# A graph network stack with its loads in another order, more warm-up products ahead of the first work, and new orders for all engines

**Profile.** How to read it: one execution, slowest core, us unless ns; L and a number is a source line. 1 busy time by engine, 2 the same in 40 slices (tenths; PEclk the granted TensorE clock), 3 DMA queues, 4 the chain that set the end, 5 groups by cost and what they waited for, 6 DMA issues and landing times.

```text
span 249.4 us, 5669 instructions; the slowest of 8 cores (247.6 to 249.4 us)
## 1 busy us (share of the span) xinstructions
PE 232.1 (93%) x1679; PEld 158.1 (63%) x1679; DVE 211.6 (85%) x726; ACT 205.2 (82%) x546; POOL 134.1 (54%) x157
## 2 busy tenths in 40 slices
...
GB/s 143 241 232 97 1 0 4 1 1 3 1 0 3 0 5 0 3 1 0 4 0 0 3 1 3 0 3 1 0 3 1 0 3 0 3 0 1 4 19 151
DMA packets 9952, 5.83 MB, mean 23 GB/s; under 512 B 321, under 2 KB 9793, under 8 KB 9922
## 3 DMA queue, kind: packets, MB, share of 16 engines
...
q10 hardware_dynamic: 2128, 1.05, 1.4%
...
HBM read 4.42 MB, written 1.05 MB: 22 GB/s over the span
## 4 chain that ended last, share of the span: by engine, by line
PE 69%; DVE 13%; ACT 10%; issue 5%; POOL 1%; DVEq 0%; POOLq 0%; ACTq 0%
PE banks L514 13%; PE banks L515 13%; PE banks L516 13%; PE banks L658 7%; ACT prob L923 5%; PE banks L647 4%; PE banks L766 3%; DVE logit L1325 3%; PE banks L753 3%; PE banks L526 2%; PE banks L732 2%; PE banks L700 2%; PE banks L590 1%; PE banks L535 1%; ACT prob L915 1%
## 5 line engine op out<-in xcount | busy, mean ns | idle before, releaser
L923 ACT ACTIVATE prob<-prob,negmax 128x128 f32<-128x128 f32 x128 | 49.3, 394 | 0.1
L1131 POOL TENSOR_TENSOR prob<-prob,rowinv 128x512 f32<-128x512 f32 x29 | 31.6, 1107 | 13.9 <-DVE rowinv L1349 13.9
L1179 POOL TENSOR_TENSOR hs_lo<-hs,hs_hi 128x512 f16<-128x512 f32 x14 | 16.6, 1185 | 34.7 <-ACT hs_hi L1046 23.0
L658 PE MATMUL banks<-u_t,probT 128*128 128x128 f32 x256 | 31.1, 276 | 0.5 <-DVE probT L1355 0.5
L658 PEld LDWEIGHTS banks<-u_t,probT 128*128 128x128 f32 x256 | 30.0, 192 | 1.5 <-DVE probT L1355 0.9
L1325 DVE CUSTOM_DVE_ANT_0 logit<-banks,l_mask_t 128x128 f32<-128x128 f32 x128 | 28.0, 283 | 0.0
L923 ACT ACTIVATION_READ_ACCUMULATOR prob<-prob,negmax 128x1 f32 x128 | 24.8, 194 | 0.0
L514 PE MATMUL banks<-agg_hi_t,wih_hi 128*128 128x512 f16 (+1 forms) x63 | 23.2, 369 | 1.1 <-DVE agg_lo_t L1442 1.1
L1249 DVE BATCH_NORM_STATS2 ln_stats_t<-xw 128x6 f32<-128x128 f32 x64 | 13.9, 279 | 11.5 <-DMA xw<-in_x 11.2
L515 PE MATMUL banks<-hs_lo,whh_hi 128*128 128x512 f16 (+1 forms) x63 | 23.2, 369 | 0.0
L514 PE MATMUL banks<-hs_hi,whh_hi 128*128 128x512 f16 (+1 forms) x63 | 23.2, 369 | 0.0
...
## 6 DMA issues: line engine op xcount, KB each, us to landing
...
```

Of the source, the lines that this page charges most:

```text
L658: last = mm(bank_of(st)[:, 0:D], probT[:, b % RPT, cols(h)], u_t[:, b % RU, cols(h)], start=(h == 0), stop=(h == HEADS - 1))
L923: a.activation(prob[:, b % RP, cols(h)], prob[:, b % RP, cols(h)], ACT.Exp, scale=sign, bias=negmax[:, b % RP, h:h + 1], accum_out=rowsum[ ...
L1131: p.tensor_tensor(four(prob[:, b % RP, c]), four(prob[:, b % RP, c]), rowinv[:, b % RP, 4 * half:4 * half + 4].unsqueeze(2) .broadcast_to( ...
L1179: p.tensor_tensor(hs_lo[:, g, :], hs[:, g, :], hs_hi[:, g, :], ALU.subtract)\
```

**Starting point.**

| what | value |
|---|---|
| time, median of 3 (lowest to highest) | 252.53 us (252.18 to 252.78) |
| profiled execution, its own time | 251.17 us |
| its span, on the slowest core (all cores) | 249.4 us (247.6 to 249.4) |
| busy: TensorE, VectorE, ScalarE, GpSimd | 232.1, 211.6, 205.2, 134.1 us |
| share of TensorE in the chain that ended last | 69% |
| longest waits of TensorE at one place | 1.5 us before the first transposes, 1.8 us before the last ones |

**Computes.**

```python
def reference(x, adj, nodemask, ...):          # x: 128 graphs x 128 nodes x 128 features
    h = jnp.maximum(_layernorm(x, axis=-1), 0.0)
    x = x + _L0_gnn_ref(h, adj, ...)   # 8 heads, masked softmax of q + k^T, leaky 0.01, attn @ (h @ fc_w), @ fp_w, sigmoid
    h = jnp.maximum(_layernorm(x, axis=-1), 0.0)
    x = x + _L1_gnn_ref(h, adj, ...)   # one head, leaky 0.2, masked softmax, attention @ (h @ W)
    h = jnp.maximum(_layernorm(x, axis=-1), 0.0)
    x = x + _L2_gnn_ref(h, adj, ...)   # ((1 + eps) h + adj @ h) @ W1 + b1, relu, @ W2 + b2
    h = jnp.maximum(_layernorm(x, axis=-1), 0.0)
    x = x + _L3_gnn_ref(h, adj, nodemask, ...)
    return x

def _L3_gnn_ref(x, adj, mask, weight, w_ih, w_hh, b_ih, b_hh):   # 5 layers of a GRU over the graph
    A = (adj != 0).astype(x.dtype)
    h = x
    for l in range(weight.shape[0]):
        m = jnp.einsum('bnd,de->bne', h, weight[l])
        agg = jnp.einsum('bij,bid->bjd', A, m)
        h = _gru_cell(agg, h, w_ih, w_hh, b_ih, b_hh)
    return h * mask[..., None]
```

**Change tried.** The order of the loads changes: the third group of x comes ahead of the weights, and the broadcast row b2 comes last of all. The list WARM_UP has four sets of products of zeros, 12, 5, 4 and 4, where it had 12 and 3; three sets now stand first in the tensor list, and the fourth near its end, where the second had stood in the middle. The fp16 identity is written in step PX, and the constants of PK:1, the keys of KB:0 and the first mask (AM:0) are written by VectorE. GpSimd gets a branch for PK, which no step of its list calls. All four lists are new. The diff is cut in the lists, of which only the first lines and the last one of the tensor list stand here.

```diff
@@ -69,7 +69,7 @@
     return sum(len(leaves(i)[1]) for i in range(k + 1)) - 1
 
 
-WARM_UP = (12,3)
+WARM_UP = (12,5,4,4)
 
 
 class Signal:
@@ -109,67 +109,66 @@
 ORDER = {
     "tensor": """
-        PH:0@0 PB@1 PQ@1 HT:0,0@0 PG:0@2 PG:1@3 KQ:0@1 PS@0 ADJ:0@4 PO@2 HT:0,1@3 S:0@6,7 U:0@2,5 S:1@0,1 PW:0@2
-        PW:1@5 S:2@6,7 ADJ:1@3 KQ:1@0 S:3@6,7 U:1@1,4 U:2@0,1 U:3@3,4 PT:0@2,6 O:0@2 PT:1@0,1 S:4@6,7 S:5@4,5 HT:0,2@1
-        O:1@0 S:6@6,7 U:4@2,4 PT:2@5,3 KQ:2@1 PT:3@4,2 ADJ:2@0 ADJ:3@5 S:7@6,7 O:2@3 O:3@1 PW:2@0 S:8@4,5 PW:3@3
-        PW:4@2 PT:4@1,6 PT:5@7,4 O:4@1 S:9@6,7 U:5@5,1 U:6@4,5 O:5@1 HT:1,0@3 U:7@4,0 PT:6@6,5 D1:0@3 HT:0,3@0
...
-        GI:19@2 GI:20@5 GU:19@3 GU:20@4 XT:2@5 XT:3@4 XT:4@5
+        PH:0@0 PH:1@1 PH:2@0 HT:0,0@1 PB@0 PQ@2 PG:0@3 PG:1@4 KQ:0@2 PO@5 U:0@4,2 S:0@0,1 HT:0,1@3 PS@4 S:1@6,7 PW:0@2
+        PW:1@5 PW:2@0 U:1@1,6 U:2@7,1 S:2@6,7 S:3@2,3 KQ:1@4 ADJ:0@6 HT:0,2@7 U:3@2,3 PW:3@1 PT:0@6,4 KQ:2@7 S:4@5,6
+        O:0@0 PT:1@1,4 S:5@5,6 PT:2@0,1 O:1@4 PW:4@2 S:6@0,1 PT:3@5,4 ADJ:1@6 ADJ:2@7 O:2@5 ADJ:3@0 O:3@1 U:4@4,1
+        U:5@5,0 S:7@6,7 PT:4@2,4 PT:5@5,1 U:6@3,2 S:8@4,5 U:7@6,2 HT:0,3@7 HT:1,0@0 O:4@1 O:5@4 V1:0@0 D1:0@3 PT:6@2,0
...
+        GH:20@1 GI:19@7 GI:20@2 GU:19@6 GU:20@3 XT:1@2 PH:3@7 XT:2@3 XT:3@2 XT:4@7
     "scalar": """
-        PX PK:0 PB PI PK:1 LA:0,0 PF HT:0,0 PQ PG:0 PG:1 KQ:0 LA:0,1 PS PL:0 PL:1 PO HT:0,1 U:0,0 U:0,1 LK:0 PW:0 PW:1
-        E:0 KQ:1 LK:1 LK:2 E:1 E:2 LA:0,2 U:3,1 E:3 LK:4 HT:0,2 E:4 PT:2,0 KQ:2 LK:5 LK:6 E:5 E:6 X1:0 PT:4,1 PW:2
-        PW:3 LK:8 E:7 E:8 HT:1,0 U:7,0 LA:0,3 LK:9 PW:4 E:9 HT:0,3 E1:0 PL:2 PT:7,0 PT:7,1 V1:0 U:8,1 PT1:0 KQ:3 LK:10
...
+        PX PF PK:0 LA:0,0 PQ HT:0,0 PG:0 PG:1 PB KQ:0 PL:0 LA:0,1 PO U:0,0 U:0,1 PL:1 HT:0,1 LA:0,2 LK:0 PW:0 PW:1
+        U:1,0 U:1,1 PS PW:2 U:2,0 E:0 E:1 KQ:1 HT:0,2 E:2 PW:3 LK:3 KQ:2 E:3 U:3,0 PT:2,0 PT:2,1 E:4 LK:5 PW:4 E:5
+        X1:0 LK:6 U:4,0 LA:0,3 PT:4,0 PT:4,1 PT:5,0 PT:5,1 U:6,1 E:6 HT:1,0 HT:0,3 E:7 V1:0 E:8 PT:6,0 KQ:3 E1:0 LK:9
...
     "gpsimd": """
-        PC LN:0,0 AM:0 LN:0,1 KB:0,0 KB:0,1 AM:1 PL:0 LN:0,2 XB:0 KB:1,0 NM:0,0 NM:0,1 KB:1,1 NM:1,0 NM:1,1 NM:2,0
-        XB:1 NM:2,1 NM:3,0 NM:3,1 AM:2 LN:0,3 KB:2,0 NM:4,0 KB:2,1 NM:4,1 NM:5,0 NM:5,1 LN:1,0 LA:1,0 NM:6,0 NM:6,1
...
+        PC LN:0,0 LN:0,1 LN:0,2 XB:0 XB:1 LN:0,3 PL:0 PL:1 AM:1 NM:0,0 NM:0,1 KB:1,0 KB:1,1 NM:1,0 NM:1,1 NM:2,0
+        NM:2,1 NM:3,0 NM:3,1 KB:2,0 AM:2 NM:4,0 NM:4,1 KB:2,1 NM:5,0 NM:5,1 LN:1,0 LA:1,0 NM:6,0 NM:6,1 XB:2 AM:3
...
     "vector": """
-        LN:0,0 LN:0,1 HT:0,0 PQ AE:0 AL:0 PG:0 AE:1 PE KQ:0 PG:1 LN:0,2 PS S:0 HT:0,1 SM:0 S:1 S:2 LN:0,3 SM:1 SM:2
-        ADJ:0 KQ:1 E:0 U:1,0 ADJ:1 U:1,1 PW:0 S:3 PW:1 E:1 PT:0,0 PT:0,1 U:2,0 U:2,1 LK:3 E:2 SM:3 PT:1,0 PT:1,1 S:4
-        O:0 S:5 E:3 SM:4 U:3,0 HT:0,2 O:1 U:4,0 U:4,1 S:6 PT:2,1 PT:3,0 SM:5 KQ:2 PT:3,1 E:4 SM:6 O:2 ADJ:2 ADJ:3 S:7
...
+        LN:0,0 AL:0 AM:0 PK:1 LN:0,1 HT:0,0 PQ LN:0,2 PG:0 PG:1 KQ:0 KB:0,0 KB:0,1 S:0 S:1 PE PW:0 LN:0,3 SM:0 SM:1 PS
+        LK:1 HT:0,1 S:2 S:3 E:0 SM:2 SM:3 LK:2 U:2,1 ADJ:0 KQ:1 E:1 HT:0,2 PW:1 PT:0,0 PW:2 PT:0,1 E:2 PW:3 S:4 O:0
+        PT:1,0 PT:1,1 SM:4 LK:4 E:3 S:5 O:1 KQ:2 PT:3,0 SM:5 S:6 U:3,1 SM:6 E:4 PT:3,1 PW:4 ADJ:1 O:2 O:3 ADJ:2 ADJ:3
...
@@ -286,7 +285,6 @@
         zeroed = signal("zeroed")
         warmed = signal("warmed")
         fcb_spread, fcb_placed, const_set = signal("fcb_spread"), signal("fcb_placed"), shared("const_set", "PK")
-        ident16_ready = signal("ident16_ready")
         G_product, G_hi_ready, G_lo_ready = signal("G_product"), signal("G_hi_ready"), signal("G_lo_ready")
         wkq_product = signal("wkq_product")
         wkq_hi_ready, wkq_lo_ready = signal("wkq_hi_ready"), signal("wkq_lo_ready")
@@ -495,13 +493,13 @@
                 sp.dma_start(fc_sb[:, 1], fc_pack[1].rearrange("h p d -> p h d")).then_inc(fp_loaded.sem, 16)
                 load_x(1)
                 load_adj(1)
+                load_x(2)
                 sp.dma_start(weight_sb[:, :], weight_pack).then_inc(weights_loaded.sem, 16)
-                load_x(2)
-                sp.dma_start(b2_sb, spread_pack.partition_broadcast(128)).then_inc(spread_loaded.sem, 16)
                 load_adj(2)
                 sp.dma_start(gru_sb[:, :].rearrange("p (l d) -> p l d", d=D), gru_pack.rearrange("l p d -> p l d")).then_inc(gru_loaded.sem, 16)
                 load_x(3)
                 load_adj(3)
+                sp.dma_start(b2_sb, spread_pack.partition_broadcast(128)).then_inc(spread_loaded.sem, 16)
 
                 sp.wait_ge(*out_stored.at(S))
 
@@ -743,7 +741,7 @@
                     elif kind == "T":
                         s = st[1]
                         l, g = GRU_STEPS[s]
-                        pe.wait_ge(*ident16_ready.at(0))
+                        pe.wait_ge(*fcb_placed.at(2))
                         pe.wait_ge(*h_lo.at(GRU_AT[l - 1, g]))
                         for free in bank_free(st):
                             pe.wait_ge(*free)
@@ -807,10 +805,7 @@
                 a = nc.scalar
                 for st in scalar_order:
                     kind = st[0]
-                    if kind == "PI":
-                        act.wait_ge(*first_loaded.at(0))
-                        a.activation(ident16[:, :], ident, ACT.Copy).then_inc(ident16_ready.sem, 1)
-                    elif kind == "PX":
+                    if kind == "PX":
                         act.wait_ge(*first_loaded.at(0))
                         act.wait_ge(*zeroed.at(5))
                         a.activation(fcb_k[:, 0:Q_ROWS].rearrange("p (half j h) -> p half j h", j=GB, h=HEADS),
@@ -818,6 +813,7 @@
                             .then_inc(fcb_placed.sem, 1)
                         a.activation(q_places(fcb_q), fcb_sb.unsqueeze(1).broadcast_to([128, 2, HEADS]), ACT.Copy)\
                             .then_inc(fcb_placed.sem, 1)
+                        a.activation(ident16[:, :], ident, ACT.Copy).then_inc(fcb_placed.sem, 1)
                     elif kind == "PK":
 
                         act.wait_ge(*first_loaded.at(0))
@@ -1066,6 +1062,13 @@
                         for tile, value in ((minus_half, -0.5), (ln_eps, LN_EPS), (minus_one, -1.0)):
                             pool.memset(tile[:, :], value).then_inc(consts_set.sem, 1)
                         pool.memset(half_col[:, :], 0.5).then_inc(consts_set.sem, 1)
+                    elif kind == "PK":
+                        pool.wait_ge(*first_loaded.at(0))
+                        heads = row_head[Q_ROWS:].unsqueeze(2).broadcast_to([128 - Q_ROWS, HEADS, N])
+                        graphs = row_graph[0:Q_ROWS].unsqueeze(2).broadcast_to([Q_ROWS, GB, N])
+                        p.tensor_tensor(k_rows[Q_ROWS:, st[1]], heads, heads, ALU.mult)
+                        p.tensor_tensor(four(q_rows[0:Q_ROWS, st[1]]), graphs, graphs, ALU.mult)\
+                            .then_inc(const_set.sem("gpsimd"), 1)
                     elif kind == "PL":
                         src, hi, lo = split_weights[st[1]]
                         pool.wait_ge(*w_hi_ready.at(st[1]))
```

More of the change, by code:

```diff
@@ L111 @@
     "tensor": """
-        PH:0@0 PB@1 PQ@1 HT:0,0@0 PG:0@2 PG:1@3 KQ:0@1 PS@0 ADJ:0@4 PO@2 HT:0,1@3 S:0@6,7 U:0@2,5 S:1@0,1 PW:0@2
-        PW:1@5 S:2@6,7 ADJ:1@3 KQ:1@0 S:3@6,7 U:1@1,4 U:2@0,1 U:3@3,4 PT:0@2,6 O:0@2 PT:1@0,1 S:4@6,7 S:5@4,5 HT:0,2@1
-        O:1@0 S:6@6,7 U:4@2,4 PT:2@5,3 KQ:2@1 PT:3@4,2 ADJ:2@0 ADJ:3@5 S:7@6,7 O:2@3 O:3@1 PW:2@0 S:8@4,5 PW:3@3
-        PW:4@2 PT:4@1,6 PT:5@7,4 O:4@1 S:9@6,7 U:5@5,1 U:6@4,5 O:5@1 HT:1,0@3 U:7@4,0 PT:6@6,5 D1:0@3 HT:0,3@0
-        S:10@6,7 O:6@4 U:8@3,1 V1:0@4 PT:7@5,6 PT:8@7,2 KQ:3@0 PT1:0@7 U:9@6,1 O1:0@7 O:7@4 S:11@6,7 S:12@2,3 PT:9@0,4
@@ L117 @@
[L117 to L126, removed]
@@ L127 @@
-        GR:15@3 GI:15@0 GR:16@2 GU:15@1 GI:16@0 GH:16@3 T:17@1 XT:0@2 GU:16@5 AG:17@3 GH:17@4 T:18@0 GR:17@1 AG:18@3
-        GU:17@2 GI:17@0 GR:18@3 GH:18@2 GI:18@0 T:19@3 GU:18@1 AG:19@0 AG:20@3 XT:1@2 GH:19@4 GR:19@5 GR:20@3 GH:20@1
-        GI:19@2 GI:20@5 GU:19@3 GU:20@4 XT:2@5 XT:3@4 XT:4@5
+        PH:0@0 PH:1@1 PH:2@0 HT:0,0@1 PB@0 PQ@2 PG:0@3 PG:1@4 KQ:0@2 PO@5 U:0@4,2 S:0@0,1 HT:0,1@3 PS@4 S:1@6,7 PW:0@2
+        PW:1@5 PW:2@0 U:1@1,6 U:2@7,1 S:2@6,7 S:3@2,3 KQ:1@4 ADJ:0@6 HT:0,2@7 U:3@2,3 PW:3@1 PT:0@6,4 KQ:2@7 S:4@5,6
@@ new lines @@
+        O:0@0 PT:1@1,4 S:5@5,6 PT:2@0,1 O:1@4 PW:4@2 S:6@0,1 PT:3@5,4 ADJ:1@6 ADJ:2@7 O:2@5 ADJ:3@0 O:3@1 U:4@4,1
+        U:5@5,0 S:7@6,7 PT:4@2,4 PT:5@5,1 U:6@3,2 S:8@4,5 U:7@6,2 HT:0,3@7 HT:1,0@0 O:4@1 O:5@4 V1:0@0 D1:0@3 PT:6@2,0
+        S:9@4,5 S:10@6,7 KQ:3@3 U:8@1,0 O:6@2 PT:7@4,5 S:11@6,7 PT1:0@2 O:7@4 O1:0@5 U:9@2,3 PT:8@6,5 S:12@0,1
+        U:10@2,3 U:11@4,6 O:8@5 PT:9@7,3 S:13@0,1 PT:10@5,7 O:9@2 O:10@7 S:14@2,3 U:12@5,7 Z:0@4 PT:11@0,1 U:13@6,0
+        O:11@1 H:0@4,2 HT:1,1@1 U:14@3,4 Y:0@2 D1:1@1 V1:1@2 PT:12@0,1 PT:13@3,2 S:15@4,5 HT:1,2@1 O:12@3 PT1:1@2
@@ new lines @@
```

(25 more changed lines are left out.)

38 lines of the change are left out of this document (19 added, 19 removed).

**After the run.** The kernel now needs 1.3% less time.

| what | before | changed kernel |
|---|---|---|
| time, median of 4 (lowest to highest) | 252.36 us (251.81 to 252.78) | 248.75 us (248.04 to 250.82) |
| ratio to before, 95% interval | 1 | 0.9873 (0.9845 to 0.9901) |
| profiled execution, its own time | 251.17 us | 248.04 us |
| its span on the slowest core (all cores) | 249.4 us (247.6 to 249.4) | 246.0 us (243.9 to 246.0) |
| TensorE busy, VectorE busy | 232.1, 211.6 us | 233.2, 215.4 us |

The account below looks back on a forecast made before the run. The end was set by how early the score pipeline starts and how tightly it runs, VectorE and ScalarE being busy; 1.0 + 1.7 + 0.6 - 1.9 + 0.8 = 2.2 us, with perhaps 0.3 us 2.5 us, so 250.0 us (247.8 to 252.6).

Parts of the forecast that it names:

- the start gets 2.2 us shorter: Start of the kernel: 1.0 + 1.7 + 0.6 - 1.9 + 0.8 = 2.2 us saved, arriving at the end nearly whole.
- The transposes: First transposes on TensorE: with the second constants moved to VectorE, they start about 1.0 us earlier than 11.20 us.
- The 21 warm-up products: TensorE before the transposes: 21 in a row carry it to about 9.5 to 10.5 us, with the clock held at full.
- the 1.7 us on G: Sixteen matmuls that build G on TensorE: with the clock held at full, they save 1.7 us of 3.62 us.
- The narrow products behind the transposes: Sixteen narrow products of PQ on TensorE, now behind the transposes instead of ahead: a cost of about 1.9 us.
- The first key and query product: TensorE in the start: with the clock held at full, this product saves about 0.6 us.
- The key blocks on VectorE: Two key blocks before the first score product, moved from GpSimd (2.03 us): they save about 0.8 us, an estimate.
- the load order is neutral: Loads: no effect expected, since weights move by one transfer and the broadcast row is needed late.
- the later orders pack equally well: Behind the start: if the rewritten orders pack equally well, an earlier start arrives at the end nearly whole.
- fewer filler products in the middle give 0.3 us: TensorE: three filler products leave the middle and four go to the end, for perhaps 0.3 us.
- the rival: Between 30 and 60 us: one misplaced wait per stage on slackless VectorE eats the gain, about 253.8 us; slower 0.17.

Follow-up runs that it names:

- the kernel made for it: The changed kernel up to the step T:1, with the order of before behind it; ratio to the kernel before 1.0076 (1.0061 to 1.0092).

**Why the prediction had the time about right and the reason wrong.**

The prediction was 250.0 us with a range of 247.8 to 252.6 us, and faster. The kernel took 248.75 us, 0.9873 of the time before (interval 0.9845 to 0.9901). The time and its direction hold; the account of where it comes from does not. That the total fell into the range is luck: the start was forecast 2.2 us shorter and got longer, and all that stands behind it was forecast to give 0.3 us and gave about 5 us.

**The main cause.** The gain comes from the new lists behind the start together with the third group of x loaded ahead of the weights, and neither gives it alone in the time of the slowest core. The new loads alone on the kernel before measured 1.0000 (0.9986 to 1.0014). All the new lists with the old loads measured 0.9988 (0.9968 to 1.0008), with a mean span of all cores 1.8 us shorter than before, but slowest cores that waited for the third group. The new lists behind the start with the new loads, but with the old order of the start and its 12 warm-up products, measured 0.9831 (0.9789 to 0.9874), no slower than the whole change. In that last kernel VectorE also wrote the first mask and key blocks and took the moments of the third group ahead of G. The mask and key blocks moved to VectorE on the kernel before, with the second constants, measured 1.0020 (1.0005 to 1.0035).

**The forecast: the start gets 2.2 us shorter.** This failed. On the slowest core of either kernel the first score product came 1.8 us later, at 22.75 us for 20.95 us; over all cores it came at 20.7 to 22.8 us for 19.5 to 21.5 us. The new start in front of the old rest made the kernel slower, 1.0136 (1.0115 to 1.0157), though of that only 0.5 us lay ahead of the first score product (21.49 us for 20.95 us), and the larger part behind it: the stretch up to the first GRU transposes took 115.0 us for 113.2 us, with 1.7 us more of idle time of TensorE, in a list that was cut. Term by term, on the slowest cores:

- The transposes were forecast 1.0 us earlier and came 1.8 us earlier (9.41 for 11.20 us). The saving came, and was larger than forecast.
- The 21 warm-up products were to carry TensorE to 9.5 or 10.5 us and hold the clock. They ended at 7.44 us, because the later ones ran at full speed (21 took 6.14 us where 12 had taken 5.27 us), and TensorE then idled 1.98 us for the first normalised group. The granted clock was 0.50 from 12 to 16 us, as before. So the 1.7 us on G did not come (3.76 us for 3.62 us). On five cores the warm-up products took 6.7 to 7.2 us and the clock fell later, but G still took 2.96 to 3.57 us.
- The narrow products behind the transposes were to cost 1.9 us. They fell into the low clock and took 3.40 us, where they had taken 1.92 us. The eight small products of PB moved behind the transposes with them, and the sum had nothing for these: they took 1.0 us (9.88 to 10.84 us). From the first transposes to G it was 4.7 us for 0.9 us, so the move cost 3.8 us. This term and that of G were each off by 1.8 to 1.9 us.
- The first key and query product was to save 0.6 us and saved 0.5 us (1.43 us for 1.90 us). This term held.
- The key blocks on VectorE were to save 0.8 us and took 1.29 us for 2.03 us. The size held, but the saving was on no path: between the first transposes and the first score product TensorE was busy for 9.68 of 9.75 us before and without a gap after, so it did not wait for the keys.

**The forecast: the load order is neutral.** This failed as well. It asked when the weights and the broadcast row are needed, and not which new wait stands in front of others. The new list of VectorE takes the moments of x(2) ahead of the low part of G, so G, the first projections and the first score product hang on that load. With the old loads in the changed kernel, the cores of one execution ran from 243.8 us, where the moments could start at 15.23 us, to 252.1 us, where they started at 20.90 us.

**The forecast: the later orders pack equally well.** They pack better. TensorE idled 1.77 us between 60 and 135 us in the kernel before, and 0.01 us in the changed one. From the first score product to the first GRU transposes the kernel before took 113.2 us, and three more kernels with the old rest 113.3, 113.5 and 115.0 us. The changed kernel took 108.7 us, and three more with the new rest 108.5, 108.5 and 108.6 us. One with the new lists only up to the GRU transposes took 110.0 us, and two others with the new rest took 111.7 us, and both had a second low stretch of the clock. Of the 4.6 us between the kernel before and the changed one, 2.1 us are idle time of TensorE that went (5.78 to 3.68 us). About 2.1 us are only work on the other side of the marks: steps of 1.3 and 1.8 us left the stretch, and three of together 1.1 us came into it. The step of 1.8 us now stands in the GRU stage, which is yet only 0.3 us longer, though one step of just 0.45 us left it for the tail. So that stage too is shorter for the same work, by about 1.1 us (an estimate from these rows).

**The forecast: fewer filler products in the middle give 0.3 us.** No run tested this by itself. The three filler products had held TensorE for 0.6 us in the GRU stage, which they no longer do, and this is part of the 1.1 us.

**What the rival said.** It had VectorE lose through misplaced waits, to 253.8 us. In the changed kernel TensorE waits nowhere longer than 0.9 us behind its start, but the mechanism is real: most of the hybrids, with a list cut where it wasn't made for it, came between 0.997 and 1.014 of the time before.

**The extra warm-up products.** They do work, for a gap that the change itself opens. With 12 instead of 21 the changed kernel measured 0.9944 (0.9927 to 0.9961), 0.7% above it: TensorE waited 3.98 us for the first normalised group and had a clock of 0.50 from 12 to 20 us. With PB and PQ ahead of the transposes, as in the kernel of 0.9831, 12 are enough.

**What stays open.** The tail is 0.9 us shorter (7.73 to 6.86 us), and no run tested why. What the order of the GRU stage gives by itself was not settled, since the kernel made for it waited 2.7 us at the seam. Which of the many moves in the first layer removed the waits was not tried one by one. Nor was it tried to leave the moments of the third group behind G in the new lists, with the mask and key blocks on VectorE and the old loads. So it is shown that the new lists need the new loads as they stand, and not that the gain needs the earlier moments.
